# Hypergraph convolution with layer norm, 32 graphs: another order of VectorE's and ScalarE's work for the last graph

## The chip, the core and the metric

One core of one Trainium2 chip runs the whole program. The metric is device time in microseconds (us), lower is better; the time given for a kernel is the median of its runs. TensorE is the engine for matrix products, VectorE (DVE in the rows) works on elements and row statistics, ScalarE (ACT) on elements and functions, GpSimd (POOL) on elements, and SyncE (SP) issues most of the transfers.

## The reference

There are 32 graphs of 256 nodes, with x of 256x256 and an adjacency matrix adj of 256x256 each. With H = (adj != 0) as zeros and ones:

```
Dn = 1 / (H w), w = first row of adj            (per node)
Be = 1 / (number of nodes in an edge)           (per edge)
conv(z, W, b) = Dn * H (Be * H^T (z W^T)) + b
h   = relu(conv(x, W1, b1))                     (256x512)
h   = layer_norm(h) * gamma + beta
y   = conv(h, W2, b2) + x
out = layernorm(x + y), each row to mean 0 and variance 1, eps = 1e-5
```

## The kernel before, in words

Nodes lie on the 128 partitions, in two tiles t = 0 and 1. For each graph the kernel builds A = H Be H^T once (`aps`), and uses it for both convolutions. Each fp32 product is made of three: the operand is cast to a high part (`a_hi`, `x_hi`, `p_hi`, `r_hi`, `y_hi`), the rest is the low part (`..._lo`), and high x high, high x low and low x high are added in PSUM.

The stages of one graph, with the engine that does each: P = A x on TensorE (`ps`); Z = P W1 (`zr`); VectorE scales and adds the bias (`v`, L678); ScalarE takes the relu (`r`, L1115); VectorE takes the row statistics of r (`stats1`, L684) while TensorE transposes r back into the banks `zr` (L464); ScalarE makes `r_hi` from both halves (L1120), VectorE `r_lo` (`split_r`, L764); TensorE projects with W2 into `ys` (L476 with the high part, L481 with the low part); VectorE scales by the reciprocal deviation and gets y (`project_out`, L783); ScalarE makes `y_hi` (L1109), GpSimd `y_lo` (L1254; for the last graph's second tile it is VectorE, `y_low`, L790); TensorE aggregates A y (`aggregate_y`; for the last graph `aggregate_last`, L511 and L516, into two banks, `qs` for tile 0 and `ps` for tile 1, so that tile 0 ends first); VectorE adds the residual and gets `t_sb` (`conv2_out`, L758), then the statistics of its rows (`stats2`, L689), and ScalarE writes the normalised rows (`normalise`, L1151), which SyncE stores (L358).

The deviations of two graphs are made together: the mean and variance of graph j's r and of graph j-2's t_sb (`means`, L708, four instructions, two where only t_sb is left), ScalarE's square root (`deviations`, L1126), then on VectorE a reciprocal and a Newton step of three small instructions (`invert` L715, `newton1` L722, `newton2` L729, `newton3` L738, whose result is `rstd`), and `shifts` (L745), which ScalarE's `normalise` waits for.

The program is a software pipeline written out by hand. Each engine has a function `slot(m, j)`; slot i works on graph i in the early stages and on graphs i-1 and i-2 in the later ones. Slots 4 to 29 come from a loop; slots 30 to 33 are unrolled. Slot 31 (i == N - 1) is the last with a graph of its own; in slots 32 and 33 only the end is left, which VectorE does in `last_slots`. Each engine takes its instructions strictly in the order in which they are written, and an instruction that waits holds all behind it. So the order in these functions sets the order of the work. `before_means` waits for the engine's own statistics; the `memset` of a spare column behind it stands between that wait and the first mean, where `conv2_out` stands in the other slots.

For graph 31 the tile 1 of the result is normalised by VectorE (`last_normalise`, L825) and stored by SyncE (L354), tile 0 by ScalarE (L1158), which issues its own store (L1225).

Of the kernel before, what the change touches and what calls it, by code (L numbers as in the profile page):

```python
# [43 lines left out]
def hypergraph_resnorm_kernel(nc, x, adj, W1, b1, gamma, beta, W2, b2, out):  # L44
# [10 lines left out]
    with ExitStack() as ctx:  # L55
# [549 lines left out]
        def _(dve):  # L605
# [89 lines left out]
            def before_means(m, j):  # L695
                if known(m, j):
                    wait(dve, st1_tile, tiles(m, j, 1))
                if known(m, j - 2):
                    wait(dve, st2_tile, tiles(m, j - 2, 1))
                wait(dve, sd_done, ones_(m, j - 1))  # L700
                wait(dve, newton_a_done, ones_(m, j - 1))
                wait(dve, shift_done, ones_(m, j - 3))
# [118 lines left out]
            def last_normalise(m, j, t):  # L821
# [3 lines left out]
                dve.tensor_scalar(out_sb[j % 2][:, t, :], t_sb[j % 2][:, t, :], mv[:, CT + t, 0:1],  # L825
                                  rstd_last[:, t:t + 1], ALU.subtract, ALU.mult).then_inc(out_last, 1)

            def last_slots(m):

                before_means(m, 0)  # L830
                dve.memset(spare[:, 1:2], 0.0)
                means(m, 0)
                y_low(m, -1, 1)
                invert(m, 0)
                newton1(m, 0)
                conv2_out(m, -1, 0)
                newton2(m, 0)
                conv2_out(m, -1, 1)
                newton3(m, 0)
                stats2(m, -1, 0)  # L840
                shifts(m, 0)
                stats2(m, -1, 1)
                before_means(m, 1)
                dve.memset(spare[:, 2:3], 0.0)
                means(m, 1)
                last_half_var(m, 1)
                invert(m, 1)
                last_root(m, 1)
                last_rstd(m, 1)
                last_shift(m, 1)  # L850
                last_normalise(m, -1, 1)
# [80 lines left out]
            def slot(m, j):  # L932
                i = number(m, j)
                rows = known(m, j) or known(m, j - 2)
                if i == N:
                    last_slots(m)
                if not known(m, j):
                    return
                if known(m, j + 1) and i != 0:
                    edge_weight(m, j + 1)  # L940
                if known(m, j):
                    conv1_out(m, j, 0)
                    if i == 0:
                        scale_w2(1)
                if known(m, j + 2) and i != 0:
                    incidence(m, j + 2)
                if known(m, j):
                    conv1_out(m, j, 1)
                    if i == 0:
                        incidence(m, j + 2)  # L950
                    else:
                        stats1(m, j, 0)
                        stats1(m, j, 1)
                if known(m, j + 1):
                    split_a(m, j + 1, 0)
                    node_weight(m, j + 1, 0)
                    split_a(m, j + 1, 1)
                    node_weight(m, j + 1, 1)
                if i == 0:
                    split_w2()  # L960
                    split_r(m, j, 0)
                    split_r(m, j, 1)
                    stats1(m, j, 0)
                    stats1(m, j, 1)
                if rows:
                    before_means(m, j)
                if known(m, j - 1):
                    conv2_out(m, j - 1, 0)
                elif rows:
                    at = max(0, i - N + 1)  # L970
                    dve.memset(spare[:, at:at + 1], 0.0)
                if rows:
                    means(m, j)
                if i == 0:
                    split_p(m, j + 1)
                    edge_guard(m, j + 2)
                if known(m, j) and i != 0:
                    split_r(m, j, 0)
                if rows:
                    invert(m, j)  # L980
                if i == 0:
                    edge_recip(m, j + 2)
                if known(m, j) and i != 0:
                    split_r(m, j, 1)
                if rows:
                    newton1(m, j)
                if known(m, j - 1):
                    conv2_out(m, j - 1, 1)
                if i == 0:
                    edge_split_high(m, j + 2)  # L990
                if rows:
                    newton2(m, j)
                if i == 0:
                    edge_split_low(m, j + 2)
                if known(m, j + 2) and i != 0:
                    edge_guard(m, j + 2)
                if known(m, j + 1):
                    node_guard(m, j + 1)
                if rows:
                    newton3(m, j)  # L1000
                if known(m, j + 2) and i != 0:
                    edge_recip(m, j + 2)
                if known(m, j + 1):
                    node_recip(m, j + 1)
                if known(m, j):
                    project_out(m, j, 0)
                if i == N - 1:
                    shifts(m, j)
                    stats2(m, j - 1, 0)
                    stats2(m, j - 1, 1)  # L1010
                if known(m, j + 1) and i != 0:
                    split_p(m, j + 1)
                if known(m, j):
                    project_out(m, j, 1)
                if known(m, j - 2) and i != N - 1:
                    shifts(m, j)
                if known(m, j + 1):
                    node_inverse(m, j + 1)
                if known(m, j - 1) and i != N - 1:
                    stats2(m, j - 1, 0)  # L1020
                    stats2(m, j - 1, 1)

# [3 lines left out]
        def _(act):  # L1026
# [144 lines left out]
            def slot(m, j):  # L1171
                i = number(m, j)
                if known(m, j):
                    relu(m, j, 0)
                if known(m, j) and i != 0:
                    relu(m, j, 1)
                if known(m, j + 1):
                    a_high(m, j + 1, 0)
                if i == 0:
                    centre_w2(1)  # L1180
                    relu(m, j, 1)
                if known(m, j + 1):
                    a_high(m, j + 1, 1)
                if i == 0:
                    w2_high()
                if known(m, j):
                    r_high(m, j, 0)
                    r_high(m, j, 1)
                if i == 0:
                    p_high(m, j + 1)  # L1190
                    beta_sums()
                if i == 0:
                    incidence(m, j + 2, 0)
                    incidence(m, j + 2, 1)
                if known(m, j):
                    deviations(m, j)
                if known(m, j + 2) and i != 0:
                    incidence(m, j + 2, 0)
                    incidence(m, j + 2, 1)
                if i == 0:  # L1200
                    beta_row_out()
                if known(m, j + 1) and i != 0:
                    p_high(m, j + 1)
                if i == 0:
                    y_high(m, j, 0)
                    y_high(m, j, 1)
                    hb_high_early(m, j + 2)
                if known(m, j + 2):
                    x_high(m, j + 2)
                if known(m, j + 1):  # L1210
                    double(m, j + 1)
                if i == N - 1:
                    y_high(m, j, 0)
                    normalise(m, j - 2, 0)
                    y_high(m, j, 1)
                    deviations(m + 1, 0)
                    normalise(m, j - 2, 1)
                elif i == N:
                    normalise(m, j - 2, 0)
                    deviations(m, 1)  # L1220
                    normalise(m, j - 2, 1)
                elif i == N + 1:
                    last_normalise(m, j - 2, 0)
                    act.wait_ge(out_tile, 2 * N - 1)
                    act.dma_start(out_rows[N - 1][:, 0:1, :], out_sb[j % 2][:, 0:1, :]) \  # L1225
                       .then_inc(out_stored[j % 2], 16)
                else:
                    if known(m, j) and i != 0:
                        y_high(m, j, 0)
                        y_high(m, j, 1)  # L1230
                    if known(m, j - 2):
                        normalise(m, j - 2, 0)
                        normalise(m, j - 2, 1)
# [134 lines left out]
```

## Time and profile before

| | |
|---|---|
| median of 3 runs | 345.43 us (344.94 to 345.55) |
| the profiled execution, device time | 345.74 us |
| its span, first to last instruction | 343.9 us |
| TensorE busy | 97% of the span |
| VectorE busy | 94% |
| ScalarE busy | 73% |
| GpSimd busy | 60% |
| mean granted TensorE clock | 0.997 of full speed |

Times in rows are microseconds from the span's start. PE is a TensorE matmul, PEld its weight load, SPq and ACTq are transfers issued by SyncE and ScalarE. A row of a timeline has the start, the length, the engine, the line, the operation and its tiles, a count where several are merged, and in brackets the idle time before it with what ended it. An instruction's row can begin before the row in front of it has ended, since the engine overlaps the two.

### The profile page before, as it was taken

What the parts mean: (1) busy time and instruction counts of PE and PEld (TensorE: products, weight loads), DVE (VectorE), ACT (ScalarE), POOL (GpSimd) and SP (SyncE); (2) the same over time, 40 slices, a digit from 0 to 9 for tenths busy, and PEclk for the clock granted to TensorE, in tenths of its full rate; (3) what the DMA queues carried; (4) which work ended last, traced back from release to release, by engine and by line L of the source; (5) the groups of instructions that cost most, each with busy time, mean ns of one, the idle gap of its engine ahead of it and who ended that gap; (6) DMA issues with size and microseconds to landing.
All of it is one profiled execution on the core that took longest, in us unless ns stands there. A gap on an engine that the chain in (4) does not pass through costs nothing.

```text
span 343.9 us, 10536 instructions
## 1 busy us (share of the span) xinstructions
PE 333.7 (97%) x2865; PEld 331.0 (96%) x2865; DVE 323.7 (94%) x1089; ACT 250.1 (73%) x596; POOL 207.8 (60%) x257
## 2 busy tenths in 40 slices
PE   7999999999999999999999999999999999999992
PEld 6899999999999999999999999999999999999982
DVE  3988999999999999999999999999999999999885
ACT  5878667787777778776777877677777767787654
POOL 2465677655567755556775555776555677655420
PEclk9999999999999999999999999999999999999998
DMA  6633233223333322333323323342232333211002
GB/s 236 210 49 79 76 111 107 66 78 92 89 107 107 95 72 76 85 98 107 107 77 91 76 77 106 107 107 66 91 87 76 107 107 104 63 55 38 30 33 91
DMA packets 31726, 31.27 MB, mean 91 GB/s; under 512 B 17984, under 2 KB 18912, under 8 KB 31712
## 3 DMA queue, kind: packets, MB, share of 16 engines
q1 hardware_dynamic: 31568, 30.98, 31.2%
q8 instruction: 6, 0.10, 0.1%
q10 hardware_dynamic: 144, 0.13, 0.1%
q14 instruction: 8, 0.07, 0.1%
HBM read 18.78 MB, written 8.39 MB: 79 GB/s over the span
## 4 chain that ended last, share of the span: by engine, by line
PE 91%; DVE 3%; DMA 2%; issue 1%; ACT 1%; POOL 1%; SPq 0%; DVEq 0%; POOLq 0%
PE ys L476 16%; PE zr L446 16%; PE ps L405 8%; PE ys L481 8%; PE qs L493 8%; PE zr L455 8%; PE zr L464 8%; PE aps L392 4%; PE aps L390 4%; PE qs L498 4%; PE ps L410 4%; DMA h_cols<-h 1%; DMA adj_in<-in_adj_dram 1%; PE ys L524 1%; DVE v L678 1%
## 5 line engine op out<-in xcount | busy, mean ns | idle before, releaser
L1261 POOL TENSOR_TENSOR hb_hi<-ht,edge_inv 128x512 fp32r<-128x512 f32 x30 | 31.6, 1054 | 105.6 <-DVE edge_inv L901 101.2
L1115 ACT ACTIVATE r<-v 128x512 f32<-128x512 f32 x64 | 40.3, 632 | 41.0 <-DVE v L678 41.0
L446 PE MATMUL zr<-w_hi,p_hi 128*128 128x256 f32 x256 | 64.7, 277 | 0.0
L446 PE MATMUL zr<-w_lo,p_hi 128*128 128x256 f32 x256 | 64.5, 276 | 0.0
L476 PE MATMUL ys<-w_hi,r_hi 128*128 128x256 f32 x256 | 61.4, 277 | 0.5 <-ACT r_hi L1120 0.5
L476 PE MATMUL ys<-w_lo,r_hi 128*128 128x256 f32 x256 | 61.3, 276 | 0.0
L1254 POOL TENSOR_TENSOR y_lo<-y,y_hi 128x256 fp32r<-128x256 f32 x63 | 46.9, 763 | 10.9 <-ACT y_hi L1109 10.7
L678 DVE SCALAR_TENSOR_TENSOR v<-zr,node_inv,b_all 128x512 f32<-128x512 f32 x64 | 47.7, 745 | 3.4 <-PE zr L455 1.6
L455 PE MATMUL zr<-w_hi,p_lo 128*128 128x256 f32 x256 | 50.2, 278 | 0.0
L1290 POOL TENSOR_TENSOR x_lo<-x_in,x_hi 128x512 fp32r<-128x512 f32 x32 | 46.6, 1455 | 5.4 <-DVE hb_lo L641 5.3
L476 PEld LDWEIGHTS ys<-w_hi,r_hi 128*128 128x128 f32 x256 | 48.2, 188 | 0.8 <-issue 0.8
L446 PEld LDWEIGHTS zr<-w_hi,p_hi 128*128 128x128 f32 x256 | 48.1, 188 | 0.1
L446 PEld LDWEIGHTS zr<-w_lo,p_hi 128*128 128x128 f32 x256 | 48.1, 188 | 0.0
L476 PEld LDWEIGHTS ys<-w_lo,r_hi 128*128 128x128 f32 x256 | 48.1, 188 | 0.0
L684 DVE BATCH_NORM_STATS2 st<-r 128x6 f32<-128x512 f32 x64 | 43.8, 687 | 3.9 <-ACT r L1115 1.0
L1109 ACT CAST y_hi<-y 128x256 fp32r<-128x256 f32 x64 | 26.0, 407 | 25.1 <-DVE y L783 25.1
L764 DVE TENSOR_TENSOR r_lo<-zr,r_hi 128x512 fp32r<-128x512 f32 x64 | 42.1, 660 | 0.0
L1299 POOL TENSOR_TENSOR res<-x,b_all 128x512 f32<-128x512 f32 x32 | 41.1, 1284 | 0.0
L1120 ACT CAST r_hi<-zr 128x512 fp32r<-128x512 f32 x64 | 34.4, 591 | 9.1 <-PE zr L464 9.1
L481 PE MATMUL ys<-w_hi,r_lo 128*128 128x256 f32 x256 | 39.7, 277 | 0.1
L455 PEld LDWEIGHTS zr<-w_hi,p_lo 128*128 128x128 f32 x256 | 38.6, 188 | 0.0
L879 DVE TENSOR_SCALAR h<-adj_in 128x512 bf16<-128x512 f32 x32 | 34.6, 1081 | 4.1 <-DMA adj_in<-in_adj_dram 4.1
(131 smaller groups left out, 988.1 us busy)
## 6 DMA issues: line engine op xcount, KB each, us to landing
adj_in<-in_adj_dram SPq DMA_DIRECT2D x32, 256.0 KB, 2.8
x_in<-in_x_dram SPq DMA_DIRECT2D x32, 256.0 KB, 2.7
out_dram<-out_sb SPq DMA_DIRECT2D x31, 256.0 KB, 2.0
w_in<-in_L_gnn_W_dram SPq DMA_DIRECT2D x2, 512.0 KB, 5.5
h_cols<-h SPq DMA_TRANSPOSE x30, 3.0
gamma_all<-in_L_gnn_gamma_dram SPq DMA_DIRECT2D x1, 256.0 KB, 5.1
b_all<-in_L_gnn_b_dram SPq DMA_DIRECT2D x1, 256.0 KB, 7.3
beta_all<-in_L_gnn_beta_dram SPq DMA_DIRECT2D x1, 256.0 KB, 7.9
```

The source lines that it names most:

```text
L446: pe.matmul(z_ps[t][:, cols], p_hi[:, k, at], w[:, k, cols], start=(k == 0 and w is w1_hi), stop=False)
L455: ins = pe.matmul(z_ps[t][:, cols], p_lo[:, k, at], w1_hi[:, k, cols], start=False, stop=(k == DT - 1))
L476: pe.matmul(y_ps[t], r_hi[:, k, at], w[:, k, :], start=(k == 0 and w is w2_hi), stop=False)
L481: ins = pe.matmul(y_ps[t], r_lo[:, k, at], w2_hi[:, k, :], start=False, stop=(k == HT_ - 1))
L678: dve.scalar_tensor_tensor(v[:, t, :], z_ps[t][:, :], node_inv[j % 2][:, t:t + 1], b1_all[:, :], ALU.mult, ALU.add).then_inc(v_tile, 1)
L684: dve.bn_stats(st[:, t, :], r[:, t, :]).then_inc(st1_tile, 1)
L764: dve.tensor_tensor(r_lo[:, 2 * k:2 * k + 2, :], r_ps[k], r_hi[:, 2 * k:2 * k + 2, :].bitcast(F32), ALU.subtract).then_inc(r_lo_tile, 1)
L879: dve.tensor_scalar(h[j % 2][:, :, :], adj_in[j % 2][:, :, :], 0.0, None, ALU.not_equal).then_inc(h_done, 1)
L1115: act.activation(r[:, t, :], v[:, t, :], ACT.Relu).then_inc(r_tile, 1)
L1254: pool.tensor_tensor(y_lo[:, t, :], y[:, t, :], y_hi[:, t, :].bitcast(F32), ALU.subtract).then_inc(y_lo_tile, 1)
L1290: pool.tensor_tensor(x_lo[:, :, :], x_in[j % 2][:, :, :], x_hi[:, :, :].bitcast(F32), ALU.subtract).then_inc(x_lo_done, 1)
L1299: pool.tensor_tensor(res[j % 2][:, :, :], x2[:, :, :], b2_all[:, :].unsqueeze(1).broadcast_to([P, CT, DO]), ALU.add).then_inc(res_done, 1)
```

## The change

On VectorE slot 31 gets a function of its own, `last_rows`. In it the four means stand ahead of graph 30's `conv2_out`, both halves of `split_r` stand next to each other, ahead of both tiles of `conv2_out`, and `conv2_out` of tile 1 stands between the two tiles of `project_out`. Of graph 30's statistics tile 0 comes behind `shifts`, and tile 1 goes to the start of `last_slots`, behind the low part of y's tile 1, which moves there from behind the means. In slot 32 `conv2_out` of graph 31's tile 0 now stands ahead of `invert` and `newton1`, and tile 1 ahead of `newton2`. ScalarE makes both tiles of `y_hi` in slot 31 ahead of graph 29's first `normalise`, and in slot 32 takes the last root (`deviations(m, 1)`, slot 33's) ahead of graph 30's first `normalise`. TensorE, GpSimd and SyncE keep their programs.

```diff
+            def last_rows(m, j):
+                before_means(m, j)
+                dve.memset(spare[:, 0:1], 0.0)
+                means(m, j)
+                split_r(m, j, 0)
+                split_r(m, j, 1)
+                invert(m, j)
+                newton1(m, j)
+                conv2_out(m, j - 1, 0)
+                newton2(m, j)
+                newton3(m, j)
+                project_out(m, j, 0)
+                conv2_out(m, j - 1, 1)
+                project_out(m, j, 1)
+                shifts(m, j)
+                stats2(m, j - 1, 0)
+
             def last_slots(m):
+                y_low(m, -1, 1)
+                stats2(m, -2, 1)
                 before_means(m, 0)
                 dve.memset(spare[:, 1:2], 0.0)
                 means(m, 0)
-                y_low(m, -1, 1)
+                conv2_out(m, -1, 0)
                 invert(m, 0)
                 newton1(m, 0)
-                conv2_out(m, -1, 0)
+                conv2_out(m, -1, 1)
                 newton2(m, 0)
-                conv2_out(m, -1, 1)
                 newton3(m, 0)
                 stats2(m, -1, 0)
                 shifts(m, 0)
...
+                if i == N - 1:
+                    last_rows(m, j)
+                    return
                 if rows:
                     before_means(m, j)
...
-                if i == N - 1:
-                    shifts(m, j)
-                    stats2(m, j - 1, 0)
-                    stats2(m, j - 1, 1)
...
                 if i == N - 1:
                     y_high(m, j, 0)
+                    y_high(m, j, 1)
                     normalise(m, j - 2, 0)
-                    y_high(m, j, 1)
                     deviations(m + 1, 0)
                     normalise(m, j - 2, 1)
                 elif i == N:
+                    deviations(m, 1)
                     normalise(m, j - 2, 0)
-                    deviations(m, 1)
                     normalise(m, j - 2, 1)
```

The rest of the diff takes the conditions `i != N - 1` out of VectorE's general slot, which slot 31 no longer reaches.

## Rows read from the trace of the kernel before

**Rows 1.** The page: busy time of the engines over the whole span.
```profile
PE 333.7 (97%) x2865; PEld 331.0 (96%) x2865; DVE 323.7 (94%) x1089; ACT 250.1 (73%) x596; POOL 207.8 (60%) x257
```

**Rows 2.** Busy time by stretch at the end; the last columns are clock, DMA share, GB/s.
```profile
337.75:341.25 3.50, 0.00 (x0) 0.00 (x0) 3.08 (x17) 1.59 (x4) 0.00 (x0) 1.00 0.20 75
341.25:341.50 0.25, 0.00 (x0) 0.00 (x0) 0.10 (x1) 0.25 (x1) 0.00 (x0) 1.00 0.73 279
341.50:343.25 1.75, 0.00 (x0) 0.00 (x0) 0.00 (x0) 0.15 (x1) 0.00 (x0) 0.62 0.74 260
```

**Rows 3.** Timeline of VectorE in slot 31.
```profile
330.20 1.48 DVE L684 BATCH_NORM_STATS2 st<-r 128x6 f32<-128x512 f32 x2
...
332.11 0.37 DVE L708 BATCH_NORM_AGGREGATE mv<-st 128x2 f32<-128x6 f32 x4
332.40 0.66 DVE L764 TENSOR_TENSOR r_lo<-zr,r_hi 128x512 fp32r<-128x512 f32 x1
...
333.06 0.66 DVE L764 TENSOR_TENSOR r_lo<-zr,r_hi 128x512 fp32r<-128x512 f32 x1
...
334.10 0.15 DVE L729 SCALAR_TENSOR_TENSOR newton_b<-newton_a,sd_inv 128x4 f32<-128x4 f32 x1
334.29 0.16 DVE L738 SCALAR_TENSOR_TENSOR rstd<-newton_b,sd_inv 128x4 f32<-128x4 f32 x1
334.48 0.48 DVE L783 SCALAR_TENSOR_TENSOR y<-ys,rstd,beta_w 128x256 f32<-128x256 f32 x1
...
335.74 0.48 DVE L783 SCALAR_TENSOR_TENSOR y<-ys,rstd,beta_w 128x256 f32<-128x256 f32 x1
```

**Rows 4.** Timeline of TensorE's weight loads in slot 31.
```profile
333.77 0.30 PEld L481 LDWEIGHTS ys<-w_hi,r_lo 128*128 128x128 f32 x2 [0.31 <-DVE r_lo L764]
```

**Rows 5.** Timeline of ScalarE in slot 31.
```profile
331.52 1.07 ACT L1120 CAST r_hi<-zr 128x512 fp32r<-128x512 f32 x2 [0.57 <-PE zr L464]
```

**Rows 6.** Timeline of VectorE in slots 32 and 33.
```profile
336.69 0.43 DVE L790 TENSOR_TENSOR y_lo<-y,y_hi 128x256 fp32r<-128x256 f32 x1 [0.30 <-ACT y_hi L1109]
337.03 0.16 DVE L715 RECIPROCAL sd_inv<-sd 128x2 f32<-128x2 f32 x1
337.23 0.16 DVE L722 SCALAR_TENSOR_TENSOR newton_a<-mv,sd_inv 128x2 f32<-128x2 f32 x1
337.60 0.48 DVE L758 SCALAR_TENSOR_TENSOR t_sb<-qs,node_inv,res 128x256 f32<-128x256 f32 x1 [0.21 <-PE qs L516]
338.00 0.15 DVE L729 SCALAR_TENSOR_TENSOR newton_b<-newton_a,sd_inv 128x2 f32<-128x2 f32 x1
338.07 0.48 DVE L758 SCALAR_TENSOR_TENSOR t_sb<-ps,node_inv,res 128x256 f32<-128x256 f32 x1
...
338.93 0.42 DVE L689 BATCH_NORM_STATS2 st<-t_sb 128x6 f32<-128x256 f32 x1
...
339.48 0.15 DVE L708 BATCH_NORM_AGGREGATE mv<-st 128x2 f32<-128x6 f32 x1
```

**Rows 7.** Timeline of ScalarE in slots 32 and 33.
```profile
339.04 0.60 ACT L1151 ACTIVATE out_sb<-t_sb,shift,rstd 128x256 f32<-128x256 f32 x1 [1.69 <-DVE shift L745]
339.67 0.30 ACT L1126 ACTIVATE sd<-mv,eps 128x2 f32<-128x2 f32 x1
339.87 0.58 ACT L1151 ACTIVATE out_sb<-t_sb,shift,rstd 128x256 f32<-128x256 f32 x1
...
341.68 0.38 ACTq L1225 DMA_DIRECT2D out_dram<-out_sb  x1
```

**Rows 8.** Timeline of SyncE's queue: the stores of graph 30 and of graph 31's tile 1.
```profile
340.48 0.33 SPq L358 DMA_DIRECT2D out_dram<-out_sb  x1
341.38 0.33 SPq L354 DMA_DIRECT2D out_dram<-out_sb  x1
```

**Rows 9.** Transfers by issuing line: KB each, median us from issue to landing.
```profile
out_dram<-out_sb SPq DMA_DIRECT2D x31, 256.0 KB, 2.0
...
out_dram<-out_sb ACTq DMA_DIRECT2D x1, 128.0 KB, 1.8
```

More of the change, by code:

```diff
@@ L1014, in slot @@
                     project_out(m, j, 1)
-                if known(m, j - 2) and i != N - 1:
+                if known(m, j - 2):
                     shifts(m, j)
@@ L1018, in slot @@
                     node_inverse(m, j + 1)
-                if known(m, j - 1) and i != N - 1:
+                if known(m, j - 1):
                     stats2(m, j - 1, 0)
```

## The prediction

> **What bounds the kernel now.** I read the page first: TensorE is busy for 97% of the span [rows 1], so over the first 31 slots nothing that VectorE does sets the time. None of that is touched: the change begins in slot 31. Then I read busy time by stretch at the end: from 337.75 on TensorE does nothing, VectorE is busy for 3.08 of 3.50 us, and behind 341.5 only transfers are left [rows 2]. So two limits follow each other. Up to the end of y's tile 1 TensorE leads, with one hole that VectorE makes: its weight load of `r_lo` at 333.77 stood idle for 0.31 us, released by `split_r` [rows 4]. From there VectorE leads, then ScalarE's last row tile, then the stores. A change here can move the end by tenths of a microsecond. About 0.2% (0.69 us) is what a measurement of this kernel can tell from no change.
>
> **Part 1, the head: `r_lo` earlier.** Statistics of r end at 330.20 + 1.48 = 331.68 [rows 3]. Before, graph 30's residual and then the means came, and the first low half began at 332.40 [rows 3]. Now the means start at about 331.7 and need 0.29 us to the next start (332.40 - 332.11), so VectorE is free at 332.0. ScalarE's two `r_hi` take 1.07 from 331.52 [rows 5], each about 0.59 with a small overlap; the first is done at about 332.11, so the first low half now starts at 332.14, held by ScalarE and no longer by VectorE. The second has no reciprocal between and starts 0.57 later (0.66 less the 0.09 by which neighbours overlap, as 336.69 + 0.43 against 337.03 [rows 6]), at 332.71; `r_hi`'s second half, done at 332.59, does not hold it. It ends at 333.37, where before it ended at 333.06 + 0.66 = 333.72 [rows 3]. TensorE's load goes from 333.77 to about 333.42: **gain 0.35**. The nearest bounds are the hole itself, 0.31 [rows 4], and 0.38 if the next load overlaps too; below, nothing, if another wait is there (a rival below).
>
> Does y follow? Tile 1 of `project_out` waits for TensorE: 335.74 becomes 335.39. VectorE must be free by then. `invert` goes at 333.28, `newton1` 0.20 later (337.03 to 337.23 [rows 6]), graph 30's residual tile 0 at 333.55, `newton2` 0.40 later (337.60 to 338.00 [rows 6]) at 333.95, `newton3` 0.19 behind it (334.10 to 334.29 [rows 3]), y's tile 0 another 0.19 behind that, at 334.33 instead of 334.48. The residual's tile 1, moved behind it, takes 334.73 to 335.21, and TensorE's last aggregation waits for it (it reads the bank that this frees); before it was long done. TensorE gets there only when its projection is through, 0.35 us before where it did, at about 335.2, so this new wait costs at most a few hundredths, and only the first half of that aggregation. y's tile 1 ends at 335.39 + 0.48 = 335.87 instead of 336.22 [rows 3]. `y_hi` of tile 1 ahead of graph 29's `normalise` on ScalarE wins nothing against before: there it came within hundredths of y. But `shifts`, which that `normalise` waits for, now stands behind y's tile 1, so in the old place `y_hi` would wait for it and for a `normalise` of 0.6 [rows 7]; the move is the cover for that. The low part of y came 0.47 behind y (336.22 to 336.69 [rows 3, 6]) and comes at 336.34. TensorE's tile 0 of A y came 1.38 behind y's end (337.60 [rows 6]), and is ready at about 337.2 to 337.25.
>
> **Part 2, the middle: what now stands ahead of the last residual.** Behind `y_low` VectorE does graph 30's second statistics (start 0.34 later, 336.68, length 0.42 as in [rows 6], end 337.10), then waits for them and makes two means. The last ones ended 0.28 behind their statistics (338.93 + 0.42 = 339.35 to 339.48 + 0.15 = 339.63 [rows 6]): 337.38. Tile 0 of graph 31's residual can start at about 337.30, where the operand is already there: 0.30 earlier than 337.60.
>
> But `deviations` of slot 32 now begins only behind those means. Before, it ran while VectorE waited for `y_hi`, because graph 30's statistics were complete by 335.7. Now the root goes 0.04 behind the means (339.63 to 339.67 [rows 6, 7]), takes 0.30 [rows 7], and `invert` starts at 337.74, not when VectorE is free from the residual (337.30 + 0.40 = 337.70): almost no idle time. `invert` to `newton1` is 0.20, `newton1` to the residual's tile 1 0.07 (338.00 to 338.07 [rows 6]): this tile starts at 338.01, before 338.07. **The gain of 0.30 is down to 0.06**, since 0.27 us of small instructions and 0.04 of waiting now stand between the two tiles, where before `newton2` alone did. Behind tile 1 `newton2` comes at 338.41, and `newton3` must wait for it with nothing between, 0.19 as in slot 31 [rows 3], at 338.60; before, tile 1 lay between them and `newton3` stood at 338.46 (0.47 ahead of the last statistics at 338.93, a distance that stays). Last statistics: 339.07 to 339.49, instead of 339.35. **The end of VectorE's chain is 0.14 us later.** Bounds: 0.04 less if root and waits go faster than the rows, 0.1 more if each wait costs a little extra.
>
> **Part 3, the stores.** ScalarE's last root goes 0.04 behind the means in both orders: before, `normalise` of graph 30's tile 0 began at 339.04 and left it free in time (339.67 [rows 7]). So putting the root first buys nothing, and the two `normalise` wait for it. The root starts at 339.81, tile 0 0.20 later (339.67 to 339.87 [rows 7]) at 340.01, tile 1 0.49 later (0.59 less 0.10), at 340.50, and ends at 341.09. Graph 30's store, 0.03 behind (339.87 + 0.58 to 340.48 [rows 7, 8]), is issued at 341.12: **0.64 later**. The stores of graph 31 are issued 0.14 later, at 341.52 and 341.82 [rows 7, 8]; ScalarE is free for its last tile at 341.0, so this is not held.
>
> Does the late store delay the last ones? Before, data began to flow at 341.32 (341.50 less 0.73 of 0.25 us [rows 2]), 0.84 behind the issue, and the three stores together kept the DMA engines busy for 0.25 x 0.73 + 1.75 x 0.74 = 1.48 us [rows 2]. Now data starts at 341.12 + 0.84 = 341.96 and all three stores are there to be sent by 342.66, before graph 30's half of the data (0.74) is out at 342.70: one block of 1.48 us without a hole, to 343.44. A store alone takes 2.0 [rows 9], so 2.0 - 0.84 - 0.74 = 0.42 is left from last data to landing: 343.86. Before it was 341.68 + 1.8 = 343.48 [rows 7, 9]. **Sum: +0.38 us**, of which 0.14 comes from VectorE and 0.24 from the DMA engines. Its lower bound is 0.14 (no contention, the issues alone), its upper 0.8, if the last halves had to wait for the landing of graph 30's store.
>
> The Trainium skill (DMA: Bandwidth & Descriptors, "Queues, rings and completion order") says that a completion increment lands only after every earlier write of that DMA engine, across its queues; so graph 31's halves could not be reported ahead of graph 30's data. No row here shows that by itself; it would make the time that of the sum.
>
> The profiled execution took 345.74 us, of which its span is 343.9 and 1.84 lies around it; the sum would make it 346.12. The median of the runs is 0.31 below the profiled one, so on that base it is 345.43 + 0.38 = **345.8 us**.
>
> **The rivals.**
>
> *Stores don't contend.* The last store lands a fixed time behind its issue whatever is ahead of it: 1.8 behind 341.82 is 343.62, +0.14, or 345.6. For: before, graph 30's data was in flight when the two last were issued, and they still landed in 1.8. Against: in 341.50:343.25 the share is already 0.74 of all 16 engines [rows 2], and there is 0.64 less room. The same page ("Anatomy of one DMA", given for GpSimd's transfers) has a fixed part of about 2.0 us that scales with nothing, which is this rival; the 128 KB store at 1.8 in all [rows 9] is already below it. Chance 0.15.
>
> *The head's gain passes through.* If the wait for slot 32's root or for `newton2` is hidden, or VectorE's small instructions cost less than I add, the last statistics come up to 0.30 earlier, as tile 0's residual does. Then the root is at 339.37, graph 30's store is issued 0.20 later than before, at 340.68, data runs from 341.52 to 343.00, landing at 343.42: -0.06, about 345.4; without contention -0.30, 345.1. For: 0.30 is won at tile 0. Against: the reciprocal cannot go before the root, and the root not before the means. Chance 0.17.
>
> *Slower: the head gains nothing.* If the second low half is not done by 333.7, because `r_hi` (ScalarE) or the statistics ahead hold the first one as long as the residual did, TensorE keeps its hole of 0.31. The point is whether the second `r_lo` ends before 333.46, where TensorE gets to it. Then the losses of parts 2 and 3 stand bare, all of them 0.35 later: 0.38 + 0.35 = +0.73, 346.2. For: the first half does change its holder, from VectorE to ScalarE. Against: [rows 5] has the first `r_hi` done 0.29 before the old start of the low half. This is also the case in which the change does not do what it says. Chance 0.1.
>
> **How the numbers follow.** The sum as forecast 0.55; stores apart 0.15; gain passes 0.17; head gains nothing 0.1; what I don't see 0.03. None of these but the slower rival reaches 0.69 us. The median of few runs moves by 0.2 to 0.3 (344.94 to 345.55 above), which blurs the edges. So the chances are: faster by over 0.2% 0.05, within 0.2% 0.83, slower by over 0.2% 0.12. The range takes in the case that the gain passes in part (345.2) and the upper bounds of the sum (346.2).
>
> **What would show it.** Right: no idle time of TensorE in front of the second pair of `r_lo` loads, y's tile 1 some 0.35 earlier against the start of slot 31, `invert` released by ScalarE's root at about 337.7, the last statistics ending 0.1 to 0.2 later than 339.35, graph 30's store issued some 0.6 later and less than 0.5 us ahead of graph 31's first, DMA busy in one block at the end. Wrong: last statistics earlier than 339.2 (the middle was mis-ordered by me), or the last store landing within 1.85 us of its issue (no contention), or y's tile 1 not earlier.

## The result and the profile after

The changed kernel is slower: 346.81 us median of 7 runs (345.7 to 347.78), against 345.19 us of 7 runs of the kernel before (344.66 to 345.55); the ratio is 1.0036, 95% interval 1.0019 to 1.0054. Forecast were 345.8 us and no change that a measurement can tell. The profiled execution took 346.21 us, its span 344.4.

Two executions of one kernel differ before the part that was changed. The statistics of r in slot 31 begin at 330.20 in the trace of before [rows 3], at 329.84 in the one of after, and at 329.06 to 330.31 in the others below; the first `v` of graph 0 (L678) already comes anywhere from 12.97 to 13.85. So the two tails are laid over each other at these statistics, and all that follows is measured from there. The tail to the issue of ScalarE's last store is 341.68 - 330.20 = 11.48 before and 341.87 - 329.84 = 12.03 after. The page gives the span to a tenth only, which is too coarse here; the stretch from 343.00 to the end, in the profile of before and in that of after, gives it to a hundredth:

```profile
343.00:343.94 0.94, 0.00 (x0) 0.00 (x0) 0.00 (x0) 0.00 (x0) 0.00 (x0) 0.50 0.02 5
343.00:344.41 1.41, 0.00 (x0) 0.00 (x0) 0.00 (x0) 0.00 (x0) 0.00 (x0) 0.50 0.35 113
```

To the end of the span the tail is 343.94 - 330.20 = 13.74 before and 344.41 - 329.84 = 14.57 after. **The change costs 0.83 us in the tail.** The clock is no part of it: from 329 to 338 TensorE's granted clock is 1.00 in both profiles, and later TensorE has no work.

VectorE in the profile of the changed kernel, slots 31 to 33 (start, length, engine, line, operation, tiles, idle time before it):

```profile
329.84 1.48 DVE L684 BATCH_NORM_STATS2 st<-r 128x6 f32<-128x512 f32 x2
...
331.78 1.29 DVE L764 TENSOR_TENSOR r_lo<-zr,r_hi 128x512 fp32r<-128x512 f32 x2
...
334.08 0.48 DVE L783 SCALAR_TENSOR_TENSOR y<-ys,rstd,beta_w 128x256 f32<-128x256 f32 x1
334.49 0.48 DVE L758 SCALAR_TENSOR_TENSOR t_sb<-qs,node_inv,res 128x256 f32<-128x256 f32 x1
335.03 0.48 DVE L783 SCALAR_TENSOR_TENSOR y<-ys,rstd,beta_w 128x256 f32<-128x256 f32 x1
335.43 0.40 DVE L745 SCALAR_TENSOR_TENSOR shift<-mv,rstd 128x2 f32<-128x2 f32 x1
335.76 0.42 DVE L689 BATCH_NORM_STATS2 st<-t_sb 128x6 f32<-128x256 f32 x1
336.09 0.40 DVE L790 TENSOR_TENSOR y_lo<-y,y_hi 128x256 fp32r<-128x256 f32 x1
336.42 0.42 DVE L689 BATCH_NORM_STATS2 st<-t_sb 128x6 f32<-128x256 f32 x1
...
337.03 0.45 DVE L758 SCALAR_TENSOR_TENSOR t_sb<-qs,node_inv,res 128x256 f32<-128x256 f32 x1
337.48 0.17 DVE L715 RECIPROCAL sd_inv<-sd 128x2 f32<-128x2 f32 x1
337.68 0.16 DVE L722 SCALAR_TENSOR_TENSOR newton_a<-mv,sd_inv 128x2 f32<-128x2 f32 x1
338.04 0.48 DVE L758 SCALAR_TENSOR_TENSOR t_sb<-ps,node_inv,res 128x256 f32<-128x256 f32 x1 [0.20 <-ACT out_sb L1169]
...
339.11 0.42 DVE L689 BATCH_NORM_STATS2 st<-t_sb 128x6 f32<-128x256 f32 x1
```

Counted from the statistics of r, y's tile 1 (L783, second row) begins at 5.19, before at 5.54 [rows 3]: the head gains 0.35, as worked out. Tile 0 of graph 31's residual begins at 7.19, before at 7.40. But tile 1 begins at 8.20, before at 7.87 [rows 6], and the row says who held it: ScalarE's `out_sb` at L1169, which is `normalise`. The last statistics end at 9.69, before at 9.15: 0.54 later, where 0.14 was forecast. Note too `shift` (L745), 0.40 long for two columns, where the same instruction in slot 32 takes 0.14.

TensorE's weight loads in the same profile, and the `y_lo` of tile 0 that GpSimd makes:

```profile
332.80 0.63 PEld L481 LDWEIGHTS ys<-w_hi,r_lo 128*128 128x128 f32 x4
...
335.87 0.19 PEld L516 LDWEIGHTS qs<-y_lo,a_hi 128*128 128x128 f32 x1 [0.21 <-POOL y_lo L1272]
...
336.10 0.19 PEld L511 LDWEIGHTS qs<-y_hi,a_hi 128*128 128x128 f32 x1
```

```profile
335.08 0.73 POOL L1272 TENSOR_TENSOR y_lo<-y,y_hi 128x256 fp32r<-128x256 f32 x1 [5.72 <-ACT y_hi L1127]
```

The four loads with `r_lo` stand in one row, without idle time between the pairs: the hole of 0.31 [rows 4] is gone. The loads for the last product, in the profile of before:

```profile
336.28 0.19 PEld L516 LDWEIGHTS qs<-y_lo,a_hi 128*128 128x128 f32 x1 [0.22 <-POOL y_lo L1254]
...
336.71 0.19 PEld L511 LDWEIGHTS qs<-y_hi,a_hi 128*128 128x128 f32 x1
```

ScalarE in the same profile:

```profile
335.55 0.41 ACT L1127 CAST y_hi<-y 128x256 fp32r<-128x256 f32 x1 [0.54 <-DVE y L783]
335.87 0.60 ACT L1169 ACTIVATE out_sb<-t_sb,shift,rstd 128x256 f32<-128x256 f32 x1
337.15 0.29 ACT L1144 ACTIVATE sd<-mv,eps 128x2 f32<-128x2 f32 x1 [0.68 <-DVE mv L708]
337.35 0.58 ACT L1169 ACTIVATE out_sb<-t_sb,shift,rstd 128x256 f32<-128x256 f32 x1
339.85 0.30 ACT L1144 ACTIVATE sd<-mv,eps 128x2 f32<-128x2 f32 x1 [1.91 <-DVE mv L708]
340.05 1.08 ACT L1169 ACTIVATE out_sb<-t_sb,shift,rstd 128x256 f32<-128x256 f32 x2
```

ScalarE stands idle for 0.68 us in front of slot 32's root, with graph 29's second `normalise` behind it; that ends at 337.35 + 0.58 = 337.93, and VectorE's residual starts 0.11 later. Graph 30's two `normalise` now stand behind the last root.

The stores, and the DMA engines' share (the column before the last):

```profile
341.15 0.33 SPq L358 DMA_DIRECT2D out_dram<-out_sb  x1
341.57 0.40 SPq L354 DMA_DIRECT2D out_dram<-out_sb  x1
```

```profile
341.87 0.38 ACTq L1243 DMA_DIRECT2D out_dram<-out_sb  x1
```

```profile
341.75:342.00 0.25, 0.00 (x0) 0.00 (x0) 0.00 (x0) 0.09 (x1) 0.00 (x0) 0.50 0.11 41
342.00:343.50 1.50, 0.00 (x0) 0.00 (x0) 0.00 (x0) 0.00 (x0) 0.00 (x0) 0.50 0.98 341
```

```profile
out_dram<-out_sb SPq DMA_DIRECT2D x1, 128.0 KB, 2.0
out_dram<-out_sb ACTq DMA_DIRECT2D x1, 128.0 KB, 2.1
```

Graph 30's store is issued at 11.31, before at 10.28: 1.03 later, where 0.64 was forecast. That is 0.42 ahead of graph 31's first, before 0.90 [rows 8]. The data is one block, 98% of 16 engines, and the last store lands in 2.1 us, not 1.8 [rows 9].

### The profile page after: what moved, and what is told of

Same layout as the page of the kernel before. It is cut to its first block, busy times and chain, and to the rows that moved or that the text cites. A ratio compares the mean times of both kernels' runs of the same rounds, so it can differ in the third digit from the quotient of the medians.

```text
span 344.4 us, 10536 instructions
## 1 busy us (share of the span) xinstructions
PE 333.6 (97%) x2865; PEld 331.3 (96%) x2865; DVE 324.5 (94%) x1090; ACT 250.2 (73%) x596; POOL 207.8 (60%) x257
## 4 chain that ended last, share of the span: by engine, by line
PE 95%; ACT 1%; DVE 1%; issue 1%; DMA 1%; POOL 0%; DVEq 0%; POOLq 0%
PE ys L476 17%; PE zr L446 16%; PE ps L405 8%; PE qs L493 8%; PE ys L481 8%; PE zr L455 8%; PE zr L464 8%; PE aps L390 4%; PE aps L392 4%; PE qs L498 4%; PE ps L410 4%; DMA adj_in<-in_adj_dram 1%; PE ys L524 1%; POOL hb_hi L1279 0%; PE ys L547 0%
## 5 line engine op out<-in xcount | busy, mean ns | idle before, releaser
L678 DVE SCALAR_TENSOR_TENSOR v<-zr,node_inv,b_all 128x512 f32<-128x512 f32 x64 | 47.7, 745 | 3.5 <-PE zr L455 1.7
L481 PE MATMUL ys<-w_hi,r_lo 128*128 128x256 f32 x256 | 39.5, 276 | 0.0
L898 DVE TENSOR_SCALAR h<-adj_in 128x512 bf16<-128x512 f32 x32 | 33.8, 1055 | 4.5 <-DMA adj_in<-in_adj_dram 4.5
```

The costliest lines, as they stand in the source:

```text
L481: ins = pe.matmul(y_ps[t], r_lo[:, k, at], w2_hi[:, k, :], start=False, stop=(k == HT_ - 1))
L678: dve.scalar_tensor_tensor(v[:, t, :], z_ps[t][:, :], node_inv[j % 2][:, t:t + 1], b1_all[:, :], ALU.mult, ALU.add).then_inc(v_tile, 1)
```

## The experiments

All stretches are from the start of the statistics of r in slot 31 to the end of the span, from each kernel's profile, to a hundredth; before has 13.74, after 14.57. The forecasts below were made with spans to a tenth (13.70 for before, 14.04 for the kernel with both of ScalarE's orders), so a difference in them can be off by up to 0.1. Medians move with the head too, and the ranges of the runs of one kernel (1.1 to 2.8 us) are wider than all steps here, so a step is read from the trace, and the median only tells whether it can be as large as that. Each kernel has one profile; where two kernels have the same order in a stretch, their rows agree within 0.02.

**The changed kernel again.** No edit.

> The changed kernel itself, once more. In the profile of its first execution tile 1 of graph 31's residual (t_sb from ps) begins at 338.04, with 0.20 us idle released by ScalarE's normalise of graph 29, and the whole tail is 0.85 us longer than before if both traces are laid over each other at the statistics of r in slot 31 (329.84 and 330.20). The medians differ by 1.6. Theory one: 0.85 is all that the order does, and the other 0.7 is how its executions happened to fall; then this comes out 0.6 to 1.1 us slower than before. Theory two: something besides the order of the tail costs time and varies from one execution to the next; then it comes out 1.3 to 2 us slower and with a wide spread, and the trace's excess lies outside slots 31 to 33.

346.31 us against 345.23, ratio 1.0033 (1.0013 to 1.0052), stretch 14.57 again. That is 1.08 slower, within the first theory's 0.6 to 1.1. The interval, 0.4 to 1.8 us, leaves room for more than the tail's 0.83, but no sign of it was found in the loop: from the first `v` of slot 1 to the statistics of r in slot 31 there are 305.18 us before (25.02 to 330.20), 305.11 in the changed kernel (24.73 to 329.84) and 305.13 in this one (24.82 to 329.95).

**Graph 29's second normalise ahead of slot 32's root.**

```diff
                     normalise(m, j - 2, 0)
-                    deviations(m + 1, 0)
                     normalise(m, j - 2, 1)
+                    deviations(m + 1, 0)
```

> ScalarE in slot 31 does both tiles of graph 29's normalise ahead of slot 32's root. Theory of the buffer wait: VectorE's residual of graph 31, tile 1, writes the buffer that graph 29's normalise of tile 1 reads, and that stands behind a root that the change made late. Then without it this residual begins 0.07 behind newton1, about 0.29 us earlier, the idle time released by ScalarE's out_sb disappears, slot 32's root does not move, and the last statistics end 0.29 earlier; total 0.3 us faster than the changed kernel. Rival: the residual is held by VectorE's own waits and small instructions; then it stays some 0.36 behind newton1 and the time does not move.

```profile
337.85 0.16 DVE L722 SCALAR_TENSOR_TENSOR newton_a<-mv,sd_inv 128x2 f32<-128x2 f32 x1
337.93 0.48 DVE L758 SCALAR_TENSOR_TENSOR t_sb<-ps,node_inv,res 128x256 f32<-128x256 f32 x1
```

The residual's tile 1 begins 0.08 behind `newton1` instead of 0.36, the idle time is gone, and ScalarE's last store is issued at 11.75 instead of 12.03. Stretch 14.29, 0.28 less; 346.13 us, ratio 1.0029 (1.0012 to 1.0046). The wait on the buffer is shown; the median moved by 0.18 and can't be told from none by itself.

**The last root behind graph 30's first normalise.**

```diff
-                    deviations(m, 1)
                     normalise(m, j - 2, 0)
+                    deviations(m, 1)
                     normalise(m, j - 2, 1)
```

> ScalarE in slot 32 takes the last root behind graph 30's first normalise, as before the change. Theory of the stores: the last root still begins 0.03 to 0.04 behind the last means, graph 30's store is issued 0.6 earlier (about 0.9 ahead of graph 31's first instead of 0.4), the two blocks of data at the end part again, the last store lands in 1.8 instead of 2.1 us, and the total falls by 0.3 us. Rival (each store lands a fixed time behind its issue): landing stays the same and the total stays the same within 0.1.

```profile
339.98 0.33 SPq L358 DMA_DIRECT2D out_dram<-out_sb  x1
340.88 0.33 SPq L354 DMA_DIRECT2D out_dram<-out_sb  x1
```

```profile
out_dram<-out_sb ACTq DMA_DIRECT2D x1, 128.0 KB, 1.8
```

Graph 30's store is again 0.90 ahead of the next, the last store is issued at 12.02, within 0.01 of the changed kernel, and lands in 1.8. Stretch 14.28, 0.29 less. 345.8 us, ratio 1.0018 (0.9999 to 1.0037). The rival, that each store lands a fixed time behind its issue, is out.

**Both.** The two edits together.

> Both: graph 29's normalise ahead of slot 32's root, and slot 33's root behind graph 30's first normalise. If the two costs are separate they add: 0.6 us faster than the changed kernel, and 0.2 to 0.3 slower than before, which is what is left of VectorE's new order (newton1 and invert between the two residual tiles, and the waits of shifts and statistics). If they hide one another the sum is that of the larger, 0.3.

Stretch 14.00: 0.57 less than 14.57, where the two alone took 0.28 and 0.29. They add. 345.38 us, ratio 1.001 (0.9991 to 1.0029). What is left over before is 0.26, within the 0.2 to 0.3 of the forecast.

**Only the low halves of r first.** The kernel before, with slot 31 of VectorE written out as:

```diff
+                if i == N - 1:
+                    before_means(m, j)
+                    dve.memset(spare[:, 0:1], 0.0)
+                    means(m, j)
+                    split_r(m, j, 0)
+                    split_r(m, j, 1)
+                    invert(m, j)
+                    newton1(m, j)
+                    conv2_out(m, j - 1, 0)
+                    newton2(m, j)
+                    conv2_out(m, j - 1, 1)
+                    newton3(m, j)
+                    project_out(m, j, 0)
+                    shifts(m, j)
+                    stats2(m, j - 1, 0)
+                    stats2(m, j - 1, 1)
+                    project_out(m, j, 1)
+                    return
```

> The kernel before, with one thing changed: in slot 31 VectorE does the means and both low halves of r ahead of graph 30's residual, and still all of graph 30's statistics between y's two tiles. Theory one (VectorE's total decides): TensorE's hole of 0.31 us is gone, but the work between the statistics of r and y's tile 1 is the same, so y's tile 1 begins where it did, 5.5 us behind the first statistics of r, and from there to the last issue of a store nothing moves (11.48 us from the statistics of r to ScalarE's store). Theory two (TensorE's hole decides, as the prediction's first part has it): y's tile 1 comes 0.3 us earlier and the time falls by 0.2 to 0.3.

```profile
330.01 1.48 DVE L684 BATCH_NORM_STATS2 st<-r 128x6 f32<-128x512 f32 x2
...
335.66 0.47 DVE L783 SCALAR_TENSOR_TENSOR y<-ys,rstd,beta_w 128x256 f32<-128x256 f32 x1
```

TensorE's hole is gone (its four L481 start at 333.08 and the next tile at 333.64, 0.56 later, before 0.85), and y's tile 1 begins at 5.65, 0.11 later than before: VectorE's own work between the two rows sets it, and `invert` no longer overlaps the second low half. The last store is issued at 11.59, 0.11 later too. Stretch 13.84, 0.10 more than before; 345.69 us, ratio 0.9993 (0.9977 to 1.0009). The 0.35 of the head is won only because graph 30's statistics were moved out of the way, and they come back later.

**Only the root first.** The kernel before, with the root in slot 32 ahead.

```diff
                 elif i == N:
+                    deviations(m, 1)
                     normalise(m, j - 2, 0)
-                    deviations(m, 1)
                     normalise(m, j - 2, 1)
```

> The kernel before, with one thing changed: in slot 32 ScalarE takes the last root ahead of graph 30's first normalise. VectorE's chain and the issues of graph 31's stores stay where they are (11.48 us behind the statistics of r). Theory of the stores: graph 30's store is issued some 0.5 later, the data of all three stores becomes one block, graph 31's stores land in 2.0 and 2.1 us instead of 1.7 and 1.8, and the stretch from the statistics of r to the end of the span grows from 13.70 to about 13.95. Rival: the landing stays at 1.8 and the stretch at 13.70.

```profile
339.20 0.29 ACT L1126 ACTIVATE sd<-mv,eps 128x2 f32<-128x2 f32 x1 [2.32 <-DVE mv L708]
339.41 1.08 ACT L1151 ACTIVATE out_sb<-t_sb,shift,rstd 128x256 f32<-128x256 f32 x2
```

The last store is issued at 341.22 - 329.74 = 11.48, as in the kernel before, and lands in 2.1. Stretch 14.03: 0.29 for this line alone, the forecast was 0.25. The median, 345.42 us and ratio 0.9987 (0.997 to 1.0004), shows nothing of it: 0.29 us is less than 0.1%, and the ten runs range over 1.12 us.

**A try at a faster order.** In `last_rows` `shifts` ahead of y's tile 1 and both of graph 30's statistics behind it; slot 32 in the order of before; the last root behind.

```diff
-                project_out(m, j, 1)
                 shifts(m, j)
+                project_out(m, j, 1)
                 stats2(m, j - 1, 0)
+                stats2(m, j - 1, 1)
...
             def last_slots(m):
-                y_low(m, -1, 1)
-                stats2(m, -2, 1)
                 before_means(m, 0)
                 dve.memset(spare[:, 1:2], 0.0)
                 means(m, 0)
-                conv2_out(m, -1, 0)
+                y_low(m, -1, 1)
                 invert(m, 0)
                 newton1(m, 0)
-                conv2_out(m, -1, 1)
+                conv2_out(m, -1, 0)
                 newton2(m, 0)
+                conv2_out(m, -1, 1)
                 newton3(m, 0)
```

> A try at a faster order: the new head with both low halves of r first, shifts ahead of y's tile 1, both statistics of graph 30 behind y's tile 1, then slot 32 in the order of before (means, low part of y, invert, newton1, residual tile 0, newton2, residual tile 1, newton3), and ScalarE's last root behind graph 30's first normalise. If the gain at y's tile 1 (0.35) is kept except for what GpSimd's low part of y's tile 0 and slot 32's root take, tile 0 of graph 31's residual begins 7.29 us behind the statistics of r instead of 7.40, and the stretch to the end of the span is 13.6 instead of 13.70. Rival: VectorE's small instructions wait for one another as in the changed kernel; then it is 13.7 or more.

```profile
335.41 0.48 DVE L783 SCALAR_TENSOR_TENSOR y<-ys,rstd,beta_w 128x256 f32<-128x256 f32 x1
335.81 0.74 DVE L689 BATCH_NORM_STATS2 st<-t_sb 128x6 f32<-128x256 f32 x2
...
336.75 0.39 DVE L790 TENSOR_TENSOR y_lo<-y,y_hi 128x256 fp32r<-128x256 f32 x1
...
337.62 0.48 DVE L758 SCALAR_TENSOR_TENSOR t_sb<-qs,node_inv,res 128x256 f32<-128x256 f32 x1
```

A miss. y's tile 1 comes at 5.20, but with both statistics and the means ahead the low part of y comes 0.86 behind y's end, not 0.47, and TensorE needs it; the residual's tile 0 begins at 7.41, where before had 7.40. Stretch 13.75; 345.66 us, ratio 0.9995 (0.9979 to 1.0011). No order tried here beats before.

**shifts ahead of y's tile 1.** The kernel with both of ScalarE's orders mended, and:

```diff
-                project_out(m, j, 1)
                 shifts(m, j)
+                project_out(m, j, 1)
                 stats2(m, j - 1, 0)
```

> As the kernel with both of ScalarE's orders mended (stretch of 14.04 from the statistics of r to the end), but VectorE does slot 31's shifts ahead of y's tile 1, not behind. There it lasted 0.40 instead of 0.15 and ended 0.02 behind GpSimd's low part of y. Theory (VectorE's instruction with two operands in SBUF waits while GpSimd's tensor_tensor runs): ahead of y's tile 1 GpSimd is not at it yet, shifts lasts 0.15, graph 30's statistics begin 0.26 earlier, the low part of y begins 0.03 instead of 0.13 behind y_hi, and the stretch falls by 0.10 to 13.94. Rival (the delay is the wait on y's own end, or the semaphores'): shifts or the statistics stay late by 0.2 to 0.3 behind y and the stretch stays.

Rows of VectorE, GpSimd and ScalarE in order of time (TensorE's are left out):

```profile
335.34 0.15 DVE L745 SCALAR_TENSOR_TENSOR shift<-mv,rstd 128x2 f32<-128x2 f32 x1
335.49 0.48 DVE L783 SCALAR_TENSOR_TENSOR y<-ys,rstd,beta_w 128x256 f32<-128x256 f32 x1
335.55 0.73 POOL L1272 TENSOR_TENSOR y_lo<-y,y_hi 128x256 fp32r<-128x256 f32 x1 [5.72 <-ACT y_hi L1127]
335.88 0.42 DVE L689 BATCH_NORM_STATS2 st<-t_sb 128x6 f32<-128x256 f32 x1
336.00 0.41 ACT L1127 CAST y_hi<-y 128x256 fp32r<-128x256 f32 x1 [0.53 <-DVE y L783]
...
336.44 0.43 DVE L790 TENSOR_TENSOR y_lo<-y,y_hi 128x256 fp32r<-128x256 f32 x1
...
338.13 0.48 DVE L758 SCALAR_TENSOR_TENSOR t_sb<-ps,node_inv,res 128x256 f32<-128x256 f32 x1
...
339.20 0.42 DVE L689 BATCH_NORM_STATS2 st<-t_sb 128x6 f32<-128x256 f32 x1
```

`shift` takes 0.15, the statistics come 0.39 behind y's start instead of 0.73 and are not held although GpSimd is at work under them, and the low part of y begins 0.03 behind `y_hi`. The last store is issued at 11.65 (before this edit 11.75), stretch 13.91 (14.00). 345.87 us, ratio 1.0007 (0.9986 to 1.0029).

All kernels together, counted from the statistics of r in slot 31; medians in us, with the median of before from the same round:

| kernel | last store issued | it lands in | stretch | median (before) |
|---|---|---|---|---|
| before | 11.48 | 1.8 | 13.74 | |
| changed | 12.03 | 2.1 | 14.57 | 346.81 (345.19) |
| changed, again | 12.02 | 2.1 | 14.57 | 346.31 (345.23) |
| changed, graph 29's second normalise ahead | 11.75 | 2.1 | 14.29 | 346.13 (345.23) |
| changed, last root behind | 12.02 | 1.8 | 14.28 | 345.8 (345.23) |
| changed, both | 11.75 | 1.8 | 14.00 | 345.38 (345.23) |
| changed, both, shifts ahead | 11.65 | 1.8 | 13.91 | 345.87 (345.45) |
| before, low halves first | 11.59 | 1.8 | 13.84 | 345.69 (345.45) |
| before, root first | 11.48 | 2.1 | 14.03 | 345.42 (345.45) |
| the try at a faster order | 11.50 | 1.8 | 13.75 | 345.66 (345.45) |

## Why the prediction was wrong

**The head** was right: `r_lo` no longer holds TensorE, y's tile 1 is 0.35 earlier. But not all of it reaches TensorE's last product. The first half of that product waits for GpSimd's `y_lo` of tile 0 (L516 in the rows of the section on the result), which comes at 6.03, before at 6.08; the loads of the second half stand behind it, at 6.26, before at 6.51. So 0.25 is left of the 0.35. The residual's tile 0, forecast at 7.10, began at 7.16 in the kernel with both of ScalarE's orders and `shifts` ahead, and at 7.19 in the changed kernel, where late means stand in front of it too. This is read from rows; no run moved GpSimd's work.

**The middle** is where it failed. The step was: "`newton1` to the residual's tile 1 0.07 ...: this tile starts at 338.01, before 338.07". That is 7.81 from the statistics of r; it came at 8.20. The prediction followed VectorE's own order and never asked what the residual waits for besides TensorE. `conv2_out` of graph 31 writes `t_sb[1]`, which graph 29's `normalise` reads; it waits for `out_tile`. Before, that `normalise` ended at 337.35, 0.72 ahead of the residual, so the wait cost nothing. The change made slot 32's means later by moving graph 30's statistics; the root waits for the means; and the `normalise` stands behind the root in ScalarE's order. The prediction did see that root begin late, and stopped there. Price 0.28 (shown by moving that one instruction).

**A second term was missing**: `shift` held for 0.25 behind y by GpSimd. Moving it ahead took 0.10 off the issue of the last store and 0.09 off the stretch. It could have been seen in the trace of before: the same instruction is held in two slots of the loop (rows in the last section).

**The rest of VectorE's new order**, `newton1` and `invert` between the residual's tiles and `newton3` behind `newton2` with nothing between, was forecast at +0.14 net of the head's gain. With the three other causes out, 13.91 - 13.74 = 0.17 is left, and 0.17 at the last store's issue too. In that kernel's rows the residual's tile 1 begins at 338.13 - 330.31 = 7.82 and the last statistics at 8.89, where the forecast has 7.81 and 8.87 and before 8.73. That the remainder has this cause is argued from these rows; it was not undone by itself.

**The stores** were right in mechanism and a little small in size: forecast +0.24 from the DMA engines, measured 0.29, both by taking the root's order out of the changed kernel and by putting it alone into the kernel before. Landing of the last store went from 1.8 to 2.1. The Trainium skill's rule (DMA: Bandwidth & Descriptors, "Queues, rings and completion order"), that a completion lands only after the earlier writes of that engine, agrees with this. The fixed part of about 2.0 us of its "Anatomy of one DMA", which the page gives for GpSimd's transfers, would have made the root's place free if it held for these stores; they landed in 1.7 to 2.1 us in all, and the time moved with the store in front.

In sum, 0.38 was forecast for the tail (0.14 on VectorE, 0.24 at the stores) and 0.83 came: 0.57 for ScalarE's two orders (0.28 and 0.29 alone), 0.09 for `shift` and 0.17 for the rest. Of these the 0.28 of the buffer and the 0.09 of `shift` had no term in the forecast. The median moved by 1.62 in the first comparison and by 1.08 in the second; what exceeds 0.83 lies within their intervals, and the traces don't account for it. With 0.83 on the forecast's own base of 345.43 the median would have been 346.26, just outside the range; the rest, up to 346.81, is open. The range's upper end, 346.2, was also too near for a median of few runs whose heads begin up to 1.25 us apart.

**The rivals**: stores apart fell to the third experiment; the gain passing through did not happen; the head gaining nothing did not happen either. The tail's 0.83 came near the 0.73 that the last of these would have given, by another way. To a time slower by over 0.2% the prediction gave 0.12, nearly all of it for that rival.

## What to carry to other kernels

When work is made late on purpose, follow it through the other engine's order: list everything that stands behind its consumer there, and who waits for each of those, buffers that come free included. A wait that is long satisfied in the trace of before has no row; look for it in the code of every instruction whose start the forecast names. And when an instruction moves, look in the trace for the same one in other slots, and at the longest of them rather than the usual one. A gain in front of one engine's hole is only as good as the work that was taken out of the way, which has to go somewhere.

The end of a program is bound by its last bytes as well: an earlier store that moves close to the last ones delays them, even if nothing waits for it.

## What the runs showed of the hardware

VectorE's `shift`, two operands in SBUF and two columns wide, lasted 0.40 us and ended at 335.83, while GpSimd's `tensor_tensor` over 128x256 ran from 335.08 to 335.81. It did so in all five profiles with that order (0.40 or 0.41), and lasted 0.15 when it stood ahead of GpSimd's instruction. In that last kernel the row statistics, with one operand, ran under GpSimd's instruction at their usual 0.42. The trace of before has it twice, at 44.51 (0.48) and at 54.61. Here are VectorE and GpSimd at the second, and one slot later, where GpSimd begins last:

```profile
54.61 0.59 DVE L745 SCALAR_TENSOR_TENSOR shift<-mv,rstd 128x2 f32<-128x2 f32 x1
...
64.70 0.15 DVE L745 SCALAR_TENSOR_TENSOR shift<-mv,rstd 128x2 f32<-128x2 f32 x1
```

```profile
54.44 0.74 POOL L1254 TENSOR_TENSOR y_lo<-y,y_hi 128x256 fp32r<-128x256 f32 x1
...
64.78 0.75 POOL L1254 TENSOR_TENSOR y_lo<-y,y_hi 128x256 fp32r<-128x256 f32 x1
```

From 64.70 to 317.03 `shift` lasted 0.15 in all 26 slots, with GpSimd's `y_lo` 0.05 to 0.09 behind its start; it stood directly behind y's tile 1 in all of them, so y's end is not what holds it. Another small instruction with two operands in SBUF, `node_inv`, was held for 0.37 to 0.73 us in one slot of nine of the ten profiles. Every held instruction ended 0.01 to 0.02 us behind GpSimd's. The Trainium skill (GPSIMD Engine Reference, Specifications) says that GpSimd shares SBUF interfaces with VectorE, with contention where VectorE has two SBUF inputs; the rows agree, and give it a size: a small instruction waits for the end of the large one.

Three stores close together kept the 16 DMA engines at 98% for 1.5 us and added 0.3 us to the landing of the last (2.1 against 1.8).
